# Two jobs of the last feed-forward layer, the masked LoRA transposes and the first LoRA product, moved one slot later

### Which function is being tuned?

```python
def _L1_xattn_ref(x1, x2, Wq, Wkv, Wo, bo):
    q = x1 @ Wq
    kv = x2 @ Wkv
    k, v = jnp.split(kv, 2, axis=-1)
    q, k, v = map(_split_heads, (q, k, v))
    attn = jnp.einsum('bhid,bhjd->bhij', q, k) * SCALE
    attn = jax.nn.softmax(attn, axis=-1)
    out = jnp.einsum('bhij,bhjd->bhid', attn, v)
    ...
    return out @ Wo + bo

def _L1_ffn_ref(hidden_states, wi, bi, wo, bo, lora_A, lora_B, gate_w, gate_b):
    B, S, D_MODEL, D_FF, E, R, TOP_K = (4, 512, 256, 1024, 8, 16, 2)
    logits = jnp.einsum('bsd,ed->bse', hidden_states, gate_w) + gate_b
    scores = jax.nn.softmax(logits, axis=-1)
    top_v, top_i = jax.lax.top_k(scores, TOP_K)
    val_sum = top_v.sum(axis=-1)
    out = jnp.zeros_like(hidden_states)
    for e in range(E):
        count = (top_i == e).sum(axis=-1).astype(hidden_states.dtype)
        gate = count * val_sum
        inter = jnp.einsum('bsd,fd->bsf', hidden_states, wi) + bi + jnp.einsum('bsr,fr->bsf', jnp.einsum('bsd,rd->bsr', hidden_states, lora_A[e]), lora_B[e])
        h = jax.nn.relu(inter)
        expert_out = jnp.einsum('bsf,df->bsd', h, wo) + bo
        out = out + gate[..., None] * expert_out
    return out
...
x = x + jnp.tanh(g_xattn[1]) * _L1_xattn_ref(_layernorm(x, axis=-1), ctx_1024, L1_xattn_Wq, L1_xattn_Wkv, L1_xattn_Wo, L1_xattn_bo)
x = x + jnp.tanh(g_ffn[1]) * _L1_ffn_ref(_layernorm(x, axis=-1), L1_ffn_wi, L1_ffn_bi, L1_ffn_wo, L1_ffn_bo, L1_ffn_lora_A, L1_ffn_lora_B, L1_ffn_gate_w, L1_ffn_gate_b)
```

### Which lines change?

Job `laT` goes from slot 14 to slot 15. Job `lora0` goes from slot 15 to slot 0 of the next round, and is counted there as belonging to two batches back, not one. No job is added or left out.

```diff
-POST_C_SLOTS = [2, 3, 4, 5, 6, 7, 8, 10, 11, 14]
-
-FFN_C_SLOTS = [13, 15, 1, 1, 2, 2, 3, 4, 5, 5, 6, 6, 9, 12]
+POST_C_SLOTS = [2, 3, 4, 5, 6, 7, 8, 10, 11, 15]
+
+FFN_C_SLOTS = [13, 0, 1, 1, 2, 2, 3, 4, 5, 5, 6, 6, 9, 12]
 SCHED_C = ([(2 * p - 2, "proj", f"qk{p}", 0) for p in range(1, 8)]
            + [(4 * k - 1, "proj", f"vv{k}", 0) for k in range(1, 4)]
            + [(13, "proj", "xT", 1), (14, "proj", "qk0", 1), (15, "proj", "vv0", 1)]
            + [(s, "post", j, -1) for s, j in zip(POST_C_SLOTS, POST_C)]
-           + [(s, "ffn", j, -1 if i < 2 else -2) for i, (s, j) in enumerate(zip(FFN_C_SLOTS, FFN_C))])
+           + [(s, "ffn", j, -1 if i < 1 else -2) for i, (s, j) in enumerate(zip(FFN_C_SLOTS, FFN_C))])
```

### What did one profiled run look like?

One profiled execution on the slowest core, in us unless ns is written; L12 is line 12 of the kernel. 1 busy time (PEld: TensorE's weight loads), 2 busy tenths in 40 slices (PEclk: granted clock), 3 DMA queues, 4 the chain that ended last, 5 costly groups with the idle time before them and its releaser, 6 DMA issues. The chain is left out here.

```text
span 1289.7 us, 24492 instructions
## 1 busy us (share of the span) xinstructions
PE 1173.9 (91%) x7722; PEld 893.4 (69%) x7723; DVE 738.9 (57%) x1817; ACT 525.5 (41%) x1721; POOL 164.5 (13%) x244
## 2 busy tenths in 40 slices
PE   3799999999972999999938999999999999999996
PEld 2577777777741566666627777878788887888775
DVE  2456666656643222222256767777786767777654
ACT  2556555665520222222235444344443534343321
POOL 2012212221222000000054020010101001000000
PEclk9899999999975999999969999999999999999998
DMA  8600000000003111111160000010100001000000
GB/s 260 254 9 17 20 12 24 24 17 8 17 17 124 48 49 41 48 45 45 37 204 11 16 18 9 2 33 0 33 0 22 10 0 33 0 9 1 10 2 15
DMA packets 38863, 49.80 MB, mean 39 GB/s; under 512 B 6528, under 2 KB 33536, under 8 KB 38816
## 3 DMA queue, kind: packets, MB, share of 16 engines
q1 hardware_dynamic: 34352, 40.28, 9.6%
q0 software_dynamic: 3120, 8.52, 2.0%
q10 hardware_dynamic: 1344, 0.40, 0.2%
HBM read 36.60 MB, written 12.58 MB: 38 GB/s over the span
## 5 line engine op out<-in xcount | busy, mean ns | idle before, releaser
L1378 ACT ACTIVATE prob<-bank,nmax 128x256 f32<-128x256 f32 x256 | 119.8, 476 | 141.9 <-DVE nmax L1622 141.9
L508 ACT ACTIVATE prob<-bank,nmax 128x128 f32<-128x128 f32 (+1 forms) x256 | 105.6, 418 | 123.3 <-DVE nmax L685 123.2
L1058 PE MATMUL bank<-w_up,xgT 128*128 x312 | 142.5, 600 | 0.8 <-ACT xgT L1004 0.8
L873 PE MATMUL bank<-kT,qz 128*128 128x64 f32 (+1 forms) x512 | 122.9, 322 | 0.0
L1031 DVE TENSOR_TENSOR hh<-bank,sg 128x512 f32<-128x512 f32 x39 | 27.0, 691 | 140.2 <-ACT sg L1010 140.2
L1058 PEld LDWEIGHTS bank<-w_up,xgT 128*128 128x128 f32 x312 | 57.0, 193 | 58.4 <-issue 58.4
L684 DVE TENSOR_REDUCE nmax<-bank 128x1 f32<-128x128 f32 x128 | 36.9, 288 | 100.2 <-PE bank L874 99.8
L1628 DVE COPY wv<-bank 128x512 f32<-128x512 f32 x128 | 87.5, 683 | 9.5 <-PE bank L1767 8.4
L1622 DVE TENSOR_REDUCE nmax<-bank 128x2 f32<-128x512 f32 x128 | 81.9, 682 | 17.5 <-PE bank L1778 16.2
L873 PEld LDWEIGHTS bank<-kT,qz 128*128 128x128 f32 x512 | 78.2, 189 | 15.7 <-issue 6.0
L1767 PE MATMUL bank<-ident,prob 128*128 128x128 f32 x512 | 84.3, 287 | 2.8 <-DVE wv L1628 2.8
(11 more groups left out here) (296 smaller groups left out, 2811.9 us busy)
## 6 DMA issues: line engine op xcount, KB each, us to landing
w_up<-w_upT SPq DMA_DIRECT2D x8, 1024.0 KB, 14.2
xg<-rows_in SPq DMA_DIRECT2D x39, 128.0 KB, 2.0
rows_out<-yy SPq DMA_DIRECT2D x39, 128.0 KB, 1.7
w_dn<-w_downT SPq DMA_DIRECT2D x8, 512.0 KB, 12.2
cT<-ctxT SPq DMA_DIRECT2D x8, 256.0 KB, 2.7
cT_raw<-ctxT SPq DMA_DIRECT2D x8, 256.0 KB, 2.7
out<-ob SPq DMA_DIRECT2D x8, 256.0 KB, 2.2
x_all<-x SPq DMA_DIRECT2D x1, 1792.0 KB, 12.2
```

The lines of the kernel that those rows point to most:

```text
L508: ins = act.activation(prob[:, s % 4, c0:c1], S_BANK[s % 4][:, c0:c1], ACT.Exp, bias=nmax[:, s % 4, t:t + 1], accum_out=den[:, t, s:s + 1])
L873: mm(o[:, o0:o1 - CHUNK], q[:, q0:q0 + P], k[:, 0:keys - CHUNK], start=True, stop=True)
L1058: ins = pe.matmul(o[:], xgT[:, u, c * P:c * P + P], w_up[:, bass.ds(e * (DC * 2 * HID) + (c * 2 * HID + half * HID), HID)], start=c == 0, ...
L1378: ins = act.activation(prob[:, s % 4, t * S:t * S + S], S_BANK[s % 2][:, t * S:t * S + S], ACT.Exp, bias=nmax[:, s % 4, t:t + 1], accum_ou ...
```

### How long did it take before?

| | |
|---|---|
| time, median of 3 runs | 1290.13 us (1288.23 to 1293.77) |
| time of the profiled execution | 1291.47 us |
| its span in the profile | 1289.7 us |
| TensorE matmuls busy (PE) | 1173.9 us, 91% |
| TensorE weight loads busy (PEld) | 893.4 us, 69% |
| VectorE busy (DVE) | 738.9 us, 57% |
| ScalarE busy (ACT) | 525.5 us, 41% |
| GpSimd busy (POOL) | 164.5 us, 13% |

### Faster or slower?

The edit cost 0.85% of the run time.

With both jobs moved the kernel takes 1301.45 us (median of 6 runs, 1298.27 to 1307.49), against 1290.21 us before: a ratio of 1.0085, 95% interval 1.0063 to 1.0108. It is slower by 11.2 us.

A forecast was written before the change was run, and what follows sets the result against it. TensorE was taken to bound the last stage's second to seventh batches, busy 68.58 of 70 us. Sum: 1290.1 + 3.4 (transposes behind vv0) + 0.6 (last batch with heads) = 1294.1 us; predicted 1294 us, between 1288.5 and 1299.5.

The forecast's parts named there:

- What ends the waits: At the batch boundary: VectorE's copy and qk0 split still hold slot 15 and vv0; first wait becomes a longer second.
- The way to the other side: VectorE and ScalarE reach the qk0 split earlier; waits go, six times 0.71 and once 1.24 us: 1284.6 us.
- The transposes behind vv0: At the batch boundary: transposes leave the shadow and add 0.56 us in each of six batches, 3.4 us.
- The LoRA job only changes place: Behind vv0: the job's three matmuls add nothing; nothing counted for its relu ahead of slot 1's exponentials.
- The price of the pause: Before slot 15: the 0.71 us wait for masked products turns into a longer wait for VectorE's copy; no cost counted.
- The last batch with heads: No vv0 there; later transposes make the LoRA job's split operand later, estimated 0.6 us more.
- The rounds without heads: In the batch after the last with heads: TensorE's order is the same and 2.64 us of waiting stay.

### Why was the prediction wrong?

The prediction was 1294 us, between 1288.5 and 1299.5 us; the time is 1301.45 us, above the range. It put 0.72 on a time within 0.5% and 0.23 on slower by more; it was slower by 0.85%.

- **What ends the waits: right.** It said that the transposes only fill time in which TensorE waits for VectorE, so that the first wait turns into a longer second one, and that vv0, the next batch's first value projection, starts where it did. The kernel before waited 0.71 us for the masked products, 0.31 us for VectorE's copy of slot 14's transposes and 0.41 us for VectorE's split of qk0; the changed one waits 1.65 us for the copy and 0.41 us for the split. With VectorE's choice of the second expert and its masked products moved behind the split, the waits for copy and split both vanished, which shows that this chain on VectorE set them. The way to the other side, by which the waits really go and the time is 1284.6 us, did not come about.
- **The transposes behind vv0: right in kind, a little too large.** It forecast 0.56 us in each of six batches. A batch grew from 73.5 to 73.9 us, 0.4 us. With the transposes ahead of vv0 it was 73.5 us again.
- **The LoRA job only changes place: right.** Moved alone it gave 1289.72 us against 1290.15 us. The relu that now stands ahead of slot 1's exponentials did no harm.
- **The price of the pause: this step failed.** The prediction let the first wait turn into a longer second one and put that at nothing, as if only the sum of the waits mattered. It left out what TensorE's clock does after a pause. Behind four of the six longer pauses between batches the granted clock fell to 1.2 GHz for 3.4 us, right in the matmuls of vv0 and of the next scores, at about 1.5 us each (75.46 us for such a batch against 73.90 us): about 6 us of the 10.6 us by which the last stage grew. The Trainium skill, "TensorE: Matmul & The Clock Gate", section "HAM oscillation — how this bites in real kernels", tells of a kernel in which waits of about 3 to 5 us make each tile start on the low clock. Here the drops came behind shorter pauses, of 1.65 to 1.91 us, and about 1 to 2 us after the matmuls had started again.
- **The last batch with heads: the size was right.** It forecast 0.6 us more. From the start of slot 15 of this batch to the transposes of the router's input in the round behind it, the kernel before took 29.11 us and the changed one 29.68 us, both at full clock. That no drop came there, behind a pause of 2.18 us, was luck: in the run with the pauses between batches filled, one came behind 2.09 us in the same place.
- **The rounds without heads: left at nothing.** The prediction said that their waits stay, and they did (2.64 us before, 2.65 us after), yet from there to the end the changed kernel took 1.1 us more in its profile, at a mean granted clock of 0.88 against 0.90. The kernel with the LoRA job moved alone took 1.0 us more there and the one with the pause filled 0.6 us less, at 0.88 and 0.92: the difference goes with the drops that an execution has there, and no run ties it to the moved jobs.

**The main cause** is the drop of TensorE's clock behind the lengthened pause. The number that shows it: with twelve unused matmuls put into that pause, and all else as changed, the kernel took 1293.21 us, 8.2 us less than without them, the wait of 0.41 us for the split and the batch of 73.9 us unchanged and the granted clock 1.00 at all six boundaries. What is left, 3.1 us over the 1290.15 us of before, agrees with the transposes behind vv0 (six times 0.4 us, 2.4 us) and the last batch with heads (0.6 us), though its 95% interval reaches from nothing to about 5 us.

For the profiled execution the sum is 4 x 1.5 + 6 x 0.4 + 0.6 + 1.1 = 10.1 us of 10.6 us. The other executions have no timeline, but each has its mean granted clock. The span times (1 - this clock) averages 49.6 us over the six executions of the changed kernel, 40.8 us over the ten with the pause filled, and 41.7 us over the 26 of the kernel before that ran beside those. At a drop's 1.5 us of time for 1.7 us of this sum, the lower clock accounts for about 8 us of the 8.5 us between the mean times of the first two, and for about 7 us of the 10.7 us between the first and the last; that is an estimate from these figures.

### What carries over to other kernels?

A job that fills a wait of TensorE can do more than cost nothing: here it also kept the clock up. Before moving such a job out, take the length of the pause that is left, look for pauses of that length elsewhere in the trace, and read the granted clock behind them in stretches of 1 us: slices of 33 us hid drops of 3.4 us. And if a wait is set by a chain on another engine, move the work that stands ahead in that chain; the job on TensorE that does the waiting can't shorten it.

### What did the runs show of the hardware?

- Each drop at a batch boundary came after TensorE had started again, not in the pause: the pause ended at 1084.09 us, the slow matmuls began at about 1085.6 us in the changed kernel, and the clock was back at 1089.0 us. In the four boundaries of the changed kernel, and the two of the kernel with the transposes first, (1 - granted clock) summed to 1.70 or 1.71 us each, which is 3.4 us at 1.2 GHz every time.
- The same pause did not always bring a drop: in the changed kernel 1.91, 1.65, 1.65 and 1.66 us did, one of 1.66 us and the first of 1.29 us did not; with the transposes first 1.91 and one of 1.65 us did, three of about 1.65 us and one of 1.30 us did not. At these six boundaries waits of 0.3 to 1.0 us brought none in any run. In the last batch with heads a pause of 2.18 us brought none in the changed kernel and one with the transposes first, and 2.09 and 1.80 us brought one each in the other two kernels with both jobs moved. What decides at such lengths was not isolated. The Trainium skill, "TensorE: Matmul & The Clock Gate", section "What's actually happening", says that the monitor behind the clock runs free of the kernel's start, so that the moment of a change varies from run to run; these two traces fit that.
- 3.4 us at half the clock lengthened a batch by 1.5 us, not by 1.7 us; where the rest is made up was not looked into.
